# Scan states kept in an SBUF ring in place of PSUM, in the state-space stage of a language-model tower

## The edit

Every scan writes its states over its input in the SBUF ring, whichever engine multiplies them by C. The product on VectorE then reads the states from the ring buffer and C from SBUF, and writes the ring buffer in place. A decay waits only for the scan that last read its bank pair, and `reset` runs only for the first decay of each bank pair, as the zeros in PSUM are no longer written over.

```diff
@@ def decay(act, i, k, first=False)
             b = 2 * (k % 2)
-            before = (k - DA_AHEAD) % STEPS
-            if before in ON_POOL:
-                if k >= DA_AHEAD:
-                    act.wait_ge(scan.sem, scan.at(i, before + 1))
-                else:
-                    act.wait_ge(scan.sem, scan.at(i - 1, before + 1))
+            if k >= DA_AHEAD:
+                act.wait_ge(scan.sem, scan.at(i, k - DA_AHEAD + 1))
             else:
-                product_done(act, i, k - DA_AHEAD)
-            if first or before not in ON_POOL:
+                act.wait_ge(scan.sem, scan.at(i - 1, STEPS + k - DA_AHEAD + 1))
+            if first:
                 reset(act, b)
@@ def scan_dve(dve, i, j, k)
             da, buf = flat(ps[:, b:b + 2, :]), flat(hb[k % HRING])
-            V.tensor_tensor_scan(out=buf if k in ON_POOL else da, data0=da, data1=buf, initial=0.0,
+            V.tensor_tensor_scan(out=buf, data0=da, data1=buf, initial=0.0,
                                  op0=ALU.mult, op1=ALU.add).then_inc(scan.sem, 1)
             if k not in ON_POOL:
                 if k == 0:
                     dve.wait_ge(bc_loaded.sem, bc_loaded.at(i))
                 dve.wait_ge(scan.sem, scan.at(i, k + 1))
-                V.tensor_tensor(hb[k % HRING], ps[:, b:b + 2, :], Cb[j][m].unsqueeze(1).broadcast_to([P, 2, BT]),
+                V.tensor_tensor(hb[k % HRING], hb[k % HRING], Cb[j][m].unsqueeze(1).broadcast_to([P, 2, BT]),
                                 ALU.mult).then_inc(hc.sem, 1)
```

## The computation

```python
dA = jnp.exp(dt[..., None] * A)                                  # decay, per channel and state
dBx = dt[..., None] * Bm[:, :, None, :] * xm[..., None]          # input
def step(h, c):
    dAt, dBxt = c
    h = dAt * h + dBxt
    return (h, h)
_, hs = lax.scan(step, h0, (dA_t, dBx_t))                        # along time
y = jnp.einsum('lbdn,bln->bld', hs, Cm)                          # product with C, sum over states
```

## Where the time went without the edit

| | |
|---|---|
| time, median of 3 runs | 3583.76 us (3581.86 to 3602.89) |
| profiled execution, its own time | 3581.8 us |
| span of the profiled execution | 3580.0 us |
| PE busy | 2908.8 us (81%) |
| DVE busy | 2137.2 us (60%) |
| POOL busy | 1998.0 us (56%) |
| ACT busy | 1398.9 us (39%) |
| mean granted TensorE clock | 0.868 |

### One profiled run, no edit

How to read it: one execution, slowest core, us unless ns; L and a number is a source line. 1 busy time by engine, 2 the same in 40 slices (tenths; PEclk the granted TensorE clock), 3 DMA queues, 4 the chain that set the end, 5 groups by cost and what they waited for, 6 DMA issues and landing times. The chain is left out here.

```text
span 3580.0 us, 42807 instructions
## 1 busy us (share of the span) xinstructions
PE 2908.8 (81%) x10700; PEld 1525.6 (43%) x10701; DVE 2137.2 (60%) x3324; ACT 1398.9 (39%) x2445; POOL 1998.0 (56%) x1133
## 2 busy tenths in 40 slices
PE   3679999757778878778787778778756699999999
PEld 3457777511222222122221222122245477777777
DVE  2223332258888888898888888898567422222222
ACT  1212323235554545545554545545323222222222
POOL 5301111047777977788778877789657422222222
PEclk9869999958888888888888888889855699999999
DMA  4300000023321222122221332123052222222222
GB/s 117 90 14 15 16 13 13 5 89 101 101 83 64 100 100 89 59 100 89 100 90 57 100 100 89 59 100 101 24 172 98 77 37 35 38 36 37 36 37 30
DMA packets 167461, 242.71 MB, mean 68 GB/s; under 512 B 27668, under 2 KB 82605, under 8 KB 167062
## 3 DMA queue, kind: packets, MB, share of 16 engines
q1 hardware_dynamic: 138614, 209.78, 18.4%
q0 software_dynamic: 28800, 32.40, 5.3%
HBM read 170.10 MB, written 59.48 MB: 64 GB/s over the span
## 5 line engine op out<-in xcount | busy, mean ns | idle before, releaser
L776 POOL TENSOR_TENSOR arena<-arena 128x1024 f32<-128x1024 f32 x336 | 787.2, 2357 | 146.6 <-PE ps L1265 146.6
L1884 DVE TENSOR_TENSOR_SCAN ps<-ps,arena 128x1024 f32<-128x1024 f32 x288 | 658.4, 2286 | 209.3 <-ACT ps L1469 195.1
L1265 PE MATMUL ps<-arena,fold 128*32 128x512 f32 x1536 | 461.0, 687 | 347.3 <-DVE arena L1875 188.3
L706 POOL DMA_INDIRECT out_dram<-arena x136 | 212.1, 1560 | 542.8 <-DVE arena L1936 466.6
L1469 ACT ACTIVATE ps<-arena,nega 128x510 f32<-128x510 f32 x768 | 491.9, 673 | 24.7 <-DVE arena L1884 17.6
L1210 PE MATMUL ps<-arena,wconv 128*96 128x512 f32 (+1 forms) x704 | 411.1, 702 | 2.1 <-DVE arena L1825 2.1
L957 PE MATMUL ps<-arena 96*128 x1088 | 378.6, 491 | 0.5 <-issue 0.5
L1936 DVE TENSOR_SCALAR arena<-ps,arena 128x192 f32<-128x192 f32 x136 | 56.8, 418 | 508.8 <-PE ps L980 508.8
L1890 DVE TENSOR_TENSOR arena<-ps,arena 128x1024 f32<-128x1024 f32 x288 | 352.6, 1224 | 11.0
L1265 PEld LDWEIGHTS ps<-arena,fold 128*32 128x32 f32 x1536 | 61.6, 115 | 678.4 <-issue 406.5
L1410 ACT ACTIVATE arena<-ps 128x768 f32<-128x768 f32 x136 | 110.3, 811 | 534.6 <-PE ps L957 534.6
(11 more groups left out here) (253 smaller groups left out, 4658.5 us busy)
## 6 DMA issues: line engine op xcount, KB each, us to landing
arena<-dt_scratch SPq DMA_DIRECT2D x192, 256.0 KB, 3.0
arena<-u_scratch SPq DMA_DIRECT2D x192, 256.0 KB, 3.5
arena<-bc_scratch SPq DMA_DIRECT2D x120, 256.0 KB, 3.8
arena<-slots_scratch SPq DMA_DIRECT2D x136, 97.0 KB, 1.9
dt_scratch<-arena SPq DMA_DIRECT2D x48, 256.0 KB, 3.5
u_scratch<-arena SPq DMA_DIRECT2D x48, 256.0 KB, 4.1
arena<-w_dram SPq DMA_DIRECT2D x2, 4608.0 KB, 30.6
out_dram<-H SPq DMA_DIRECT2D x16, 384.0 KB, 2.7
```

What stands on the lines that cost most here:

```text
L706: gp.indirect_dma_start(out=out, out_offset=bass.IndirectOffsetOnAxis(ap=tok_s[j], axis=0), in_=ys[j], in_offset=None, compute_op=ALU.add) ...
L776: nc.gpsimd.tensor_tensor(hb[k % HRING], ub[q % 2], Bb[j][m].unsqueeze(1).broadcast_to([P, 2, BT]), ALU.mult)\
L1265: last = nc.tensor.matmul(ps[r:r + 32, 4, :], fold[:, :], hb[k % HRING][:, s, :], start=(m == 0), stop=(m == GROUPS - 1))
L1884: V.tensor_tensor_scan(out=buf if k in ON_POOL else da, data0=da, data1=buf, initial=0.0, op0=ALU.mult, op1=ALU.add).then_inc(scan.sem, 1)
```

## On the chip

New time over old: 1.0735, so slower.

The kernel after takes 3851.18 us in the median of 4 runs (3848.75 to 3857.61), against 3582.9 us for the kernel before (4 runs beside it): a ratio of 1.0735, 95% interval 1.0701 to 1.0770, or 268 us more.

What follows compares the result with a forecast made beforehand. VectorE set the pace before; after, GpSimd's 409 and products' 97 us per 500 us cannot overlap, and with 80 idle make 586. The extra 86 times 3.65, about 315 us, gives 3,900 us, range 3,700 to 4,120.

Steps and rivals of the forecast that it cites:

- exclude each other: Scan phase: VectorE products with two SBUF operands and GpSimd's multiplies cannot overlap, as four-column L1809 lasted 4.58 us beside two multiplies.
- The sum: Scan phase, per 500 us: GpSimd 409 plus products 97 plus 80 idle makes 586 us; 86 more times 3.65, about 315.
- The earlier decays: Scan phase: decays starting right after their scan may give back most of VectorE's 52 us idle per 500 us.
- The other side: Scan phase: products not locked out, earlier decays return 40 of 52 us per stretch, 146 in all: 3,440 us; faster 0.09.

## Looking back

### Why the prediction was right in direction and range, and where a step was off

The prediction was 3,900 us (3,700 to 4,120) and slower with a chance of 0.87; measured were 3851.18 us.

**The main cause.** Products of VectorE that read both operands from SBUF and GpSimd's multiplies exclude each other. With the operand move alone, and everything else as before, the kernel took 3868.93 us; with one operand read from PSUM and everything else as changed, apart from one added wait, it took 3648.15 us and all 288 products 1.22 us. After the change the product takes 1224 ns when GpSimd is idle, and 2783 ns in the mean. The prediction took this from a four-column operation of before with two SBUF inputs that lasted 4.58 us beside two GpSimd multiplies; that reading held for an operation of 1024 columns.

The Trainium skill, page "SBUF — State Buffer", section "Who interferes with whom", states that a VectorE instruction with two SBUF inputs contends with a GpSimd instruction that reads SBUF. The traces agree: 1224 ns with one operand in PSUM, 2783 ns in the mean with none. In the section "SBUF: two separate sides" the same page of the Trainium skill says that whichever of the two starts first has the shared ports for its whole instruction, and that the other is blocked. Here a product that had begun to wait at 1612.71 us was passed by multiplies shown as starting from 1614.86 us on, so the wait can be longer than one instruction.

**The sum.** It put GpSimd's 409 us and the products' 97 us of a 500 us stretch of the scan phase end to end, 506 us, and let 80 of GpSimd's 91 idle us stay: 586 us, plus 315 us in all. The 80 was a guess. The scan phase grew to 2069.5 us, over 3.65 such stretches 567 us each: 19 us a stretch less than the 586, 69 us in all. The phase before was 1800 us long and not the 1823 that the forecast scaled by, which takes 23 of them back and leaves about the 50 us between forecast and measurement.

The 19 us do not lie in the idle time. In the trace of the kernel after, from the start of the first product to the end of the last, neither GpSimd nor a product is busy for 334 us, about 91 us a stretch: nearly all of GpSimd's earlier idle time stayed, more than the 80 that were put in. What the sum had too high is the work. GpSimd was busy for 1457 us of the phase before, where 409 us a stretch make 1493. And the two kinds of work were not wholly end to end: 1457 us and the products' 353 us make 1810 us, but the time in which GpSimd or a product is busy is 1738 us, so they overlap by some 71 us, which the sum put at nothing. An estimate by stretch from these numbers is 11 us more idle time, 10 us less work and 20 us of overlap. One such handover: the product that started to wait at 1612.71 us ended 1.08 us after the last multiply that it waited for, and a product takes 1.22 us alone. That the forecast came within 50 us is in part luck, as these errors partly cancel.

On VectorE's side the account closes too, from the groups of the two traces: products +449 us, waits for decays -106 (195 to 89), five small operations of the norms -41 (118.5 to 77.2; four-column ones, of which one was seen above to wait for GpSimd), scans -10, other waits -24: +268 us, as measured.

**The earlier decays.** The prediction took VectorE's 52 us of idle time per stretch for decays held up by the product, and said that decays started right after their scan may give back most of it. This step failed. The waits did fall, to 19 us in the same stretch, but not for that reason. With the operand moved alone and the decays released as late as before, they fell in the whole kernel from 195 to 103 us; with the whole change they came to 89. When GpSimd's multiplies were cut to 8 columns in 7 blocks, they came back to 199 us, with the earlier decays in place. They had mostly been hidden by a later VectorE.

All that the change does beside moving the operand is worth about 18 us. The operand alone took 3868.93 us and the whole change 3851.18 us. With products that read PSUM and a wait for the next decays added before each, the kernel took 3666.67 us without the rest of the change and 3648.15 us with it. Products that run freely without this added wait were seen only in the blocks with narrow multiplies: these took 115.1 us in the mean, against 113.9 us before, no gain either.

The trace of before shows why. It is the timeline from 1497 to 1510 us, ScalarE and the scan that waits:

```profile
1503.37 0.68 ACT L1551 ACTIVATE arena<-ps,vc 96x512 f32<-96x512 f32 x1 [3.84 <-PE ps L1241]
1503.96 1.47 ACT L1509 ACTIVATE arena<-arena 128x1536 f32<-128x1536 f32 x1
1505.33 1.14 ACT L1556 ACTIVATE arena<-arena 96x1024 f32<-96x1024 f32 x1
1506.48 1.28 ACT L1469 ACT_TABLE_LOAD   x1
...
1507.78 1.30 ACT L1469 ACTIVATE ps<-arena,nega 128x510 f32<-128x510 f32 x2
...
1509.18 2.30 DVE L1884 TENSOR_TENSOR_SCAN ps<-ps,arena 128x1024 f32<-128x1024 f32 x1 [6.19 <-ACT ps L1469]
```

Ahead of the decay in ScalarE's queue stands a wait of 3.84 us for TensorE's gate product, then come three other operations and a table load. The long waits come from such places, not from the release of the PSUM banks: of the 195 us, 166 lie in 32 waits of 2 us and more, and in none of these had the decay, or the reset ahead of it, itself waited for VectorE for more than 0.03 us. In 14 of them, 93 us, ScalarE had been held up at the gate product as here. A wait that starts earlier in a queue that is itself late gains nothing. On other steps ScalarE had been waiting for the product (562 us in all before), but VectorE wasn't kept waiting by ScalarE there.

**The other side.** Free products with earlier decays were priced at 3,440 us. That was too low on both counts: the products are locked out, and with the exclusion taken away the rest of the change brought 18 us where the earlier decays were priced at 146.

What stays open: why GpSimd kept its turn over 28 of the 288 products, which took 7.9 to 10.4 us, and gave it up to 100 others was not tried, nor whether these 28 long waits, 220 us, go away if GpSimd's multiplies are ordered otherwise.

### What to carry to other kernels

Before moving an operand from PSUM to SBUF, look at what GpSimd does at the same time: add the busy time of its SBUF work to that of the VectorE operations that would have two SBUF inputs, and compare the sum with the stretch. Here it was 506 of 500 us, and the move cost 268 us, far more than the freed PSUM gave. A tiny operation with an absurd mean in the profile is worth a look: here one of four columns took 5.5 us, and that was the exclusion already showing. A wait of the engine that sets the pace has to be followed to what kept its releaser busy: only if the releaser was itself waiting for the thing that is moved up can the move help.

### What the runs showed of the hardware that was not expected

A waiting VectorE product is not sure of the next turn. Of the 288 products of the kernel after, 28 took 7.9 to 10.4 us: GpSimd ran two to four further operations of 2.35 us back to back past them, after the one that they had found running. Of the 125 others that took 1.5 us or more, 100 got in ahead of a GpSimd operation whose record follows on the last one just as closely. One of these products, and GpSimd beside it (start us, us, engine, line):

```profile
1562.81 3.39 DVE L1886 TENSOR_TENSOR arena<-arena 128x1024 f32<-128x1024 f32 x1
```

```profile
1562.75 2.37 POOL L776 TENSOR_TENSOR arena<-arena 128x1024 f32<-128x1024 f32 x1
1565.06 3.35 POOL L799 TENSOR_TENSOR arena<-arena 96x1024 f32<-96x1024 f32 x1
```

The product ended at 1566.20 us, and the second GpSimd operation, 2.35 us long in the kernel before, took 3.35 us, so it had waited for the product. What decides between the two cases these traces do not show.

In the other direction a GpSimd operation lost at most 1.1 us, less than one product: a multiply that started at 1604.47 us, 0.16 us behind a product, took 3.35 us in place of 2.35. In these traces the longest wait is lopsided, about 9 us for VectorE and about 1 us for GpSimd.
